# Three refining sweeps of an eigenvalue search in place of four

## The edit

`ROUNDS` is 3 in place of 4. The refining loop runs three times; `BLOCKS` falls from 160 to 128, and with it the share of background work for each block changes. The last lines, which take the middle of the interval, are as before; the interval is 16 times wider.

```diff
-ROUNDS = 4
+ROUNDS = 3
 CUTS = 15
 BLOCK = 8
```

## The computation

```python
def _L0_gnn_ref(x, adj, Wg0, bg0, Wg1, bg1, Wih, Whh, bih, bhh):
    h = relu(einsum('ts,bsh->bth', adj, x @ Wg0 + bg0))
    h = relu(einsum('ts,bsh->bth', adj, h @ Wg1 + bg1))
    for p in range(1, MAX_SKIP + 1):
        nw = Tv // p
        wins = h[:, :nw * p, :].reshape(Bv * nw, p, Hd)
        last = _lstm_last(Wih[p - 1], Whh[p - 1], bih[p - 1], bhh[p - 1], wins)
        h = h.at[:, arange(nw) * p + (p - 1), :].set(last.reshape(Bv, nw, Hd))
    return h

def _L2_gnn_ref(features, A, W1, b1, W2, b2):
    deg = sum(A, axis=0) + sum(A, axis=1) - diagonal(A)
    L_norm = d_inv_sqrt[:, None] * (diag(deg) - A) * d_inv_sqrt[None, :]
    _, U = eigh(L_norm)
    h = relu(einsum('mn,bnd->bmd', U.T, features) @ W1 + b1)
    return einsum('nm,bmd->bnd', U, h @ W2 + b2)
```

## The kernel as it stood

| | us |
|---|---|
| median of 3 runs (lowest, highest) | 4922.91 (4918.95, 4925.89) |
| profiled execution, its own time | 4920.12 |
| profiled execution, span | 4918.4 |
| busy in the span: PE, DVE, ACT, POOL | 3340.6, 3942.0, 1404.9, 957.0 |
| mean granted clock of TensorE | 0.693 |

### One profiled run, no edit

The page is one execution under the profiler, slowest core; times in us unless marked ns, Lnnn a source line. Parts: engine busy times, 40 slices in busy tenths (PEclk is TensorE's granted clock), DMA queues, the critical chain, the costliest instruction groups (busy, mean ns, idle before and its releaser), DMA issues. The chain is left out here.

```text
span 4918.4 us, 79102 instructions
## 1 busy us (share of the span) xinstructions
PE 3340.6 (68%) x21568; PEld 2331.9 (47%) x21568; DVE 3942.0 (80%) x22003; ACT 1404.9 (29%) x4438; POOL 957.0 (19%) x3459
## 2 busy tenths in 40 slices
PE   4777666666666666666675776656773999859664
PEld 4666655555555555666432322323222565624532
DVE  7898888888877777777899999999897997342476
ACT  2323333333333333333232464444341111000000
POOL 2232223222333332222100142222220000000000
PEclk9855555555555555555587898888885999879756
DMA  2000000000000000000000000000000000000001
GB/s 70 2 2 2 2 2 2 2 1 2 2 1 1 1 1 1 1 1 1 1 1 1 1 1 1 1 1 0 1 1 0 1 1 1 1 0 0 0 0 34
DMA packets 14206, 17.77 MB, mean 4 GB/s; under 512 B 407, under 2 KB 10046, under 8 KB 13758
## 3 DMA queue, kind: packets, MB, share of 16 engines
q1 hardware_dynamic: 13758, 12.67, 0.9%
HBM read 8.47 MB, written 4.19 MB: 3 GB/s over the span
## 5 line engine op out<-in xcount | busy, mean ns | idle before, releaser
L1128 DVE SCALAR_TENSOR_TENSOR lanes<-lanes,rows,poly 128x60 f32<-128x60 f32 x2560 | 602.0, 281 | 10.2 <-DVE poly L1147 0.5
L1136 DVE SCALAR_TENSOR_TENSOR poly<-poly,off,lanes 128x60 f32<-128x60 f32 x2560 | 595.9, 269 | 0.0
L611 PE MATMUL totals<-pp_sum,ones 128*128 128x2 f32 x768 | 225.3, 363 | 470.5 <-DVE pp_sum L418 470.5
L573 PEld LDWEIGHTS product<-x_parts,A_parts 128*128 128x128 bf16 x11136 | 436.3, 112 | 58.6 <-DVE A_parts L356 42.9
L573 PE MATMUL product<-x_parts,A_parts 128*128 128x3 bf16 x11136 | 421.7, 168 | 43.3 <-DVE A_parts L356 41.9
L611 PEld LDWEIGHTS totals<-pp_sum,ones 128*128 128x128 f32 x768 | 192.3, 311 | 503.3 <-DVE pp_sum L418 503.3
L532 POOL TENSOR_SCALAR x_scaled<-vwv,sc 128x4 f32<-128x4 f32 (+3 forms) x510 | 177.2, 348 | 1060.4 <-DVE prod_x L375 505.5
L935 PE MATMUL both_signs<-signs,identb 128*128 128x480 bf16 x320 | 137.6, 430 | 315.8 <-PEq L65 315.6
L1034 ACT ACTIVATE signs<-poly 128x1080 bf16<-128x1080 f32 x160 | 176.4, 1103 | 584.8 <-ACTq L65 584.8
L899 PE MATMUL gate_ps<-h_sb,u 128*128 128x512 f32 (+1 forms) x504 | 332.4, 772 | 9.2 <-ACT gate L1016 9.2
L662 ACT ACTIVATE vwv<-v,sc 128x8 f32<-128x8 f32 (+3 forms) x510 | 152.3, 299 | 581.8 <-DVE sc L397 556.5
(11 more groups left out here) (498 smaller groups left out, 8486.7 us busy)
## 6 DMA issues: line engine op xcount, KB each, us to landing
out_dram<-x_sb SPq DMA_DIRECT2D x4, 1024.0 KB, 7.3
adj_sb<-adj_dram SPq DMA_DIRECT2D x1, 1024.0 KB, 5.2
alpha<-L_gnn_alpha_train_dram SPq DMA_DIRECT2D x1, 256.0 KB
w<-L_gnn_Wg_dram SPq DMA_DIRECT2D x2, 64.0 KB
w<-L_gnn_W_dram SPq DMA_DIRECT2D x2, 64.0 KB
edge_row<-L_gnn_src_dram SPq DMA_DIRECT2D x1, 128.0 KB
edge_row<-L_gnn_dst_dram SPq DMA_DIRECT2D x1, 128.0 KB
x_sb<-x_dram SPq DMA_DIRECT2D x4, 0.5 KB, 10.6
```

The source lines that it names most:

```text
L573: last = pe.matmul(product[:, r, 0:PARTS], parts[:, i, c, r * P:(r + 1) * P], x_parts[:, c, :], start=(c == c0 and i == 0), stop=(c == C - ...
L611: pe.matmul(totals[:, 0:2], k.ones[:], pp_sum[:], start=True, stop=True).then_inc(dot_ready, 1)
L1128: pair(dve.scalar_tensor_tensor(out=term[:, way, :], in0=flat, scalar=rows[:, way, row:row + 1], in1=poly[:, b, way, s + 1, :], op0=ALU.su ...
L1136: pair(dve.scalar_tensor_tensor(out=poly[:, b, way, s + 2, :], in0=poly[:, b, way, s, :], scalar=off2[:, way, row:row + 1], in1=term[:, wa ...
```

## Timing with the edit

The edit saved 4.8% of the run time.

| | before | after |
|---|---|---|
| median of 3 runs (lowest, highest), us | 4922.91 (4918.95, 4925.89) | 4684.29 (4683.43, 4684.37) |
| span of the profiled execution, us | 4918.4 | 4682.6 |
| mean granted clock of TensorE | 0.693 | 0.696 |

The ratio is 0.9517, with a 95% interval of 0.95 to 0.9534: 238.6 us faster by the medians, 235.8 us by the two profiled spans. It lies inside the range that was given.

What follows compares the result with a forecast made beforehand. VectorE's serial recurrence was taken to bound the sweeps. From 4922.9 us, minus 240.5 for the removed refining sweep, plus 6 for new VectorE waits, came about 4688 us, range 4668 to 4722.

Steps and rivals of the forecast that it cites:

- VectorE's chain is the bound, and the hidden work stays hidden: In the sweeps, VectorE's serial recurrence of 32 blocks sets the time; TensorE, ScalarE and GpSimd work behind it.
- the refining sweeps' extra of 8.6 us: Refining sweeps, 249.1 against 240.5 us: the 8.6 us between was read as GpSimd's multiplications' cost to VectorE, moved, not removed.
- the term of 240.5 us: Gain from removing one of four refining sweeps, taken from the first sweep, in which GpSimd is nearly idle.
- the 6 us allowed for new waits of VectorE: Denser background per block was to add 6 us of VectorE waits for the freeing of its buffer.
- the loss in the gate units of the last sweep: The 6 us of new VectorE waits were expected to fall unevenly, in the gate units of the last sweep.
- The strongest case against a gain: Gates, GpSimd state and tanh bound each of 128 blocks, adding 1.9 us: about 4923 us; same 0.01, slower 0.02.

## Looking back

### Why the time was predicted well although one reading was wrong

**The main cause: one bare refining sweep of VectorE is gone, and GpSimd takes 11 us of it back.** With four refining sweeps and the background paced so that it was done before the last of them, that last one took 245.6 us, alone on VectorE. With the change, the operations of VectorE that run beside GpSimd's and are stretched by them took 29.5 us too much in place of 18.6. That makes 245.6 - 10.9 = 234.7 us. The waits for the last counts at the ends of the sweeps, first before and then after (total us, times, longest us), take back a little more:

```profile
DVE count L1167 <- DVEq L65: 7.2, 5, 4.7
```

```profile
DVE count L1167 <- DVEq L65: 7.0, 4, 4.3
```

The bare sweep had 1.4 us of such a wait, but the total fell by only 0.2, so 1.2 us are lost and 233.5 remain; measured to the end of its last L1194, the search is 1284.0 - 1050.2 = 233.8 us shorter. Behind it 2.9 us more were won: 3.5 in the back transform, whose program is the same and where TensorE was granted 0.78 in place of 0.76, less some tenths elsewhere. Ahead of it 0.9 us were lost. This makes 235.8 us between the two profiled spans; between the medians it is 238.6.

**VectorE's chain is the bound, and the hidden work stays hidden: right.** The background given out over 128 blocks in place of 160 raised TensorE's busy share of a sweep to 0.82 to 0.84 at the ends of the search, but VectorE's wait ahead of a block's end stayed at 0.25 us each, 31.7 us in 128 blocks. The bare fourth sweep also ran with TensorE at its lower clock level, a granted 0.50, and cost VectorE nothing: it took 245.6 us, where with GpSimd's operations cut to one column after the change the last sweep, at a granted 0.95, took 245.7.

**The step that failed: the refining sweeps' extra of 8.6 us was read as GpSimd's cost, which would only move.** I took the first sweep, 240.5 us with GpSimd nearly idle, as the price of a bare one, and ascribed the rest of the 249.1 us to GpSimd. The third refining sweep before the change already speaks against that: GpSimd was busy beside it and no operation was stretched, yet it took 249.0 us, 4.7 of them a wait for its last counts. In the mean of the last three sweeps before, the stretch was 2.6 us and not 8.6. A refining sweep that follows another has 5.5 to 5.9 us between the end of its predecessor's count (L1167) and its first recurrence instruction, which go with it when it goes; the first sweep has none. The timeline after the change at one such turn:

```profile
3213.67 0.66 DVE L1167 TENSOR_REDUCE count<-total 128x60 f32<-128x480 f32 x1 [1.08 <-DVEq L65]
...
3215.24 0.22 DVE L1195 SCALAR_TENSOR_TENSOR lam<-moved,width,lam 128x4 f32<-128x4 f32 x1
3218.69 0.15 DVE L1186 TENSOR_SCALAR width<-width 128x1 f32<-128x1 f32 x1 [3.23 <-issue]
...
3220.12 0.47 DVE L1128 SCALAR_TENSOR_TENSOR lanes<-lanes,rows,poly 128x60 f32<-128x60 f32 x2
```

From 3214.33, the end of the count, to 3220.12 are 5.8 us, 3.2 of them idle at the turn of the loop. So the term of 240.5 us should have been 245.6.

**The second step that missed: the 6 us allowed for new waits of VectorE.** I had put them on the freeing of its buffer, and no such wait came. What came was GpSimd's stretch, which was not conserved, as I had assumed, but grew from 18.6 to 29.5 us at the same GpSimd work (265.5 us busy in the sweeps before, 265.6 after). Nor was the loss in the gate units of the last sweep: 8.2 of the 10.9 us lie in the first refining sweep, where GpSimd's busy time rose from about 63 to 99 us. With GpSimd's operations cut to one column and TensorE and ScalarE at their work, the stretch is zero, and the search is 28.5 us shorter after the change and 17.8 us before it. That the total came out within 4 us of the forecast 4688 was luck: the two errors nearly cancel, -240.5 + 6 = -234.5 forecast for the search and -233.8 found.

**Which operations are stretched fits a lock on a port.** GpSimd and VectorE collide only in some of VectorE's operations. The recurrence's two operations (L1128 and L1136), which read one tensor from PSUM and one from SBUF, never took over 291 ns after the change, though 935 of them ran wholly inside a GpSimd operation; the rescaling operations, with all operands in SBUF, took up to 1.24 us, against a usual 0.22 to 0.41. The Trainium skill, "SBUF — State Buffer", section "Who interferes with whom", states that a VectorE instruction with at most one SBUF input outside the two-port modes does not contend with GpSimd, that one in a two-port mode does, or one with two SBUF inputs against a GpSimd operation that reads SBUF, and that the later one is blocked until the earlier ends. The traces agree in that each of the 78 stretched operations started inside a GpSimd operation and ended 0.05 to 0.27 us after it did, always by nearly the same time for operations of one line (0.14 us for L1133). Of the operations on these lines that started inside a GpSimd operation and were not stretched, eleven did so in its last 0.11 us, and two in its first 5 ns. L1133 and L1142 read only one tensor; whether they run in a two-port mode, no trace here shows. That a sweep with its rescaling operands in PSUM would be free of it was not tried.

**Why the stretch grew by more than half at the same work stays open in part.** It repeats: with four refining sweeps and the pacing of the kernel after the change it was 29.4 us, sweep by sweep the same. With the kernel after the change paced 5% denser still it was 31.5 us. So it goes with the pacing. Density by itself would give no growth if GpSimd's operations fell by chance: a rescaling operation comes once in a block, 160 times in 1284 us before and 128 times in 1050 us after, and by these rates the same 265 us of GpSimd would meet it some 33 or 32 times (an estimate). L1133 was stretched 19 times before and 27 after. That points to where in a block GpSimd's operations fall, as does the third refining sweep before, with 56 us of GpSimd and no stretch, but no run here varied that alone.

**The strongest case against a gain, that the first layer's chain of gates, GpSimd states and tanh becomes the bound, did not come.** It would have shown as waits of VectorE, and those ahead of a block's end stayed at 0.25 us. Of the slack behind the bound, though, TensorE's wait for signs fell from 316 to 167 us.

### What to carry to other kernels

When a loop on the bounding engine loses one turn, price the turn from one that runs bare, the loop's own turn-around included; a first pass that stands outside the loop is not that turn. Work that was spread over the removed turn moves into the others: look for its price not only in the waits but in the lengths of the bounding engine's instructions (minimum, median and maximum of a line), because here GpSimd's collisions with VectorE showed as longer instructions and in no wait. An error of 5 us in what is removed and one of 5 us in what is given back cancelled here, and a total that fits does not show that its terms do.

### What the runs showed of the hardware that was not expected

- The same program of the back transform took 109.0, 112.5 or 116.0 us, at a mean granted clock of TensorE of 0.78, 0.76 and 0.71, in kernels that differ only ahead of it.
- The turn of VectorE's loop leaves it idle for 3.0 to 3.3 us; why was not tested.
- A VectorE operation of 0.28 us with its operands in SBUF (L1133, L1140) that starts inside a GpSimd operation can take up to 1.24 us and ends about 0.14 us after it; with those of other lines, 48 such collisions cost 29.5 us of a search of 1050.
